# Operand sums of an FFN kernel made by GpSimd instead of VectorE, and the order of the first pair

**Profile.** How to read it: one execution, slowest core, us unless ns; L and a number is a source line. 1 busy time by engine, 2 the same in 40 slices (tenths; PEclk the granted TensorE clock), 3 DMA queues, 4 the chain that set the end, 5 groups by cost and what they waited for, 6 DMA issues and landing times.

```text
span 1623.9 us, 19843 instructions
## 1 busy us (share of the span) xinstructions
PE 1595.2 (98%) x7004; PEld 1300.8 (80%) x7004; DVE 1052.0 (65%) x1725; ACT 684.6 (42%) x1211; POOL 144.4 (9%) x241
## 2 busy tenths in 40 slices
PE   6899999999999999999998999999999999999999
PEld 5688888888888888877887888888888888888777
DVE  7876666666668986554547666666666787555432
ACT  6444344443445454443435344444434444444321
POOL 0010000000000132001100000000000000000011
PEclk9899999999999999999999999999999999999999
DMA  6243333333357655545543333333333754335342
GB/s 204 62 145 111 104 103 106 104 105 108 107 198 255 212 177 187 163 158 188 188 147 101 106 109 105 105 110 110 111 110 110 261 174 148 106 119 166 98 162 85
DMA packets 92613, 224.39 MB, mean 138 GB/s; under 512 B 12578, under 2 KB 14754, under 8 KB 92514
## 3 DMA queue, kind: packets, MB, share of 16 engines
q1 hardware_dynamic: 74994, 165.69, 32.5%
q0 software_dynamic: 17520, 57.42, 9.6%
HBM read 173.78 MB, written 49.28 MB: 137 GB/s over the span
## 4 chain that ended last, share of the span: by engine, by line
PE 97%; DVE 2%; SPq 0%; issue 0%; ACT 0%; DMA 0%; ACTq 0%; DVEq 0%
PE bank L1479 96%; DVE xr L974 0%; DVE w L974 0%; PE bank L1715 0%; SPq L403 0%; DMA raw<-in_a_gu 0%; DVE r_mv L1124 0%; ACT r_mv L644 0%; ACT w L644 0%; SPq L358 0%; DVE s_tmp L1010 0%; PE bank L1721 0%; DVE b_st L1054 0%; SPq L391 0%; ACT ev L644 0%
## 5 line engine op out<-in xcount | busy, mean ns | idle before, releaser
L1479 PE MATMUL bank<-xr,w 128*128 128x512 f32 x6232 | 1461.9, 391 | 25.1 <-DVE xr L974 13.5
L1479 PEld LDWEIGHTS bank<-xr,w 128*128 128x128 f32 x6232 | 1174.3, 189 | 277.5 <-ACT ev L644 12.4
L974 DVE TENSOR_TENSOR w<-raw,w 128x512 fp32r<-128x512 f32 (+1 forms) x266 | 180.5, 682 | 209.4 <-ACT w L644 209.1
L644 ACT ACTIVATE w<-raw 128x512 fp32r<-128x512 f32 (+1 forms) x266 | 164.3, 621 | 248.0 <-PE bank L1479 243.4
L974 DVE TENSOR_TENSOR w<-s_tmp,w 128x512 fp32r<-128x512 f32 x168 | 115.4, 688 | 183.3 <-ACT w L644 183.2
L644 ACT ACTIVATE ev<-bank 128x512 f32<-128x512 f32 x142 | 83.9, 597 | 251.8 <-PE bank L1479 251.5
L644 ACT ACTIVATE w<-s_tmp 128x512 fp32r<-128x512 f32 x168 | 104.9, 626 | 138.3 <-PE bank L1479 66.1
L974 DVE TENSOR_TENSOR xr<-x_tile,xr 128x512 fp32r<-128x512 f32 x216 | 151.9, 722 | 2.0 <-ACT xr L644 1.9
L644 ACT ACTIVATE xr<-x_tile 128x512 fp32r<-128x512 f32 x216 | 129.1, 617 | 4.2 <-DMA x_tile<-in_x_t 2.3
L974 DVE TENSOR_TENSOR w<-x_tile,w 128x512 fp32r<-128x512 f32 x100 | 75.1, 751 | 76.1 <-ACT w L644 75.1
L644 ACT ACTIVATE w<-x_tile 128x512 fp32r<-128x512 f32 x100 | 63.2, 632 | 143.0 <-PE bank L1479 143.0
(11 more groups left out here) (121 smaller groups left out, 895.4 us busy)
## 6 DMA issues: line engine op xcount, KB each, us to landing
raw<-in_w_stream SPq DMA_DIRECT2D x122, 512.0 KB, 3.9
x_tile<-op_d SPq DMA_DIRECT2D x140, 256.0 KB, 2.7
op_d<-t_tmp POOLq DMA_DIRECT2D x80, 256.0 KB, 3.0
op_d<-ev POOLq DMA_DIRECT2D x60, 256.0 KB, 2.3
x_tile<-in_w_stream SPq DMA_DIRECT2D x60, 256.0 KB, 4.3
raw<-in_w_stream SPq DMA_DIRECT2D x56, 256.0 KB, 3.5
b_raw<-in_b_gu SPq DMA_DIRECT2D x88, 128.0 KB, 2.6
x_tile<-in_x_t SPq DMA_DIRECT2D x32, 256.0 KB, 5.8
```

Of the source, the lines that this page charges most:

```text
L644: return ae.activation(dst, src, ACT.Copy)
L974: return ve.tensor_tensor(dst, src, high.bitcast(fp32), ALU.subtract)
L1479: return pe.matmul(ps, left, right, start=start, stop=stop, skip_group_check=True)
```

**Starting point.**

- median of 3 runs: 1623.95 us (1623.5 to 1625.99)
- profiled execution, its own time: 1625.73 us
- its span: 1623.9 us
- TensorE matmul busy: 1595.2 us, 98%
- VectorE busy: 1052.0 us, 65%
- ScalarE busy: 684.6 us, 42%
- GpSimd busy: 144.4 us, 9%
- mean granted clock: 0.995

**Reference program.**

```
gate = x @ W_gate.T + 0.5 * (x @ A_gate.T) @ B_gate.T
up   = x @ W_up.T   + 0.5 * (x @ A_up.T) @ B_up.T
act  = silu(gate) * up                       # 2752 columns
c    = act @ W_down.T + 0.5 * (act @ A_down.T) @ B_down.T
out  = x + c @ base_w.T + base_b + 2 * sum over the top 2 of 8 experts of w_e * (c @ A_e.T) @ B_e.T
```

**Patch.** Six edits. (1) The four differences of every two pairs are made by GpSimd, Y0-X0 ahead of the store of that tile, the other three in a row behind the store of Y[1] and ahead of their three stores; VectorE's functions and their calls go. ScalarE waits for `op_calc` once more before it reuses `ev` in the down projection. (2) In super 0 the raw inputs of k = 3 are loaded into `t_tmp`, so that their low parts have to wait for no sum, and VectorE makes these four low parts ahead of the four sums of k = 3. `p_high(0, 1)`, whose target shares memory with them, waits for their last readers. (3) VectorE makes the four T2 low parts ahead of the two p_low. (4) In pair 0 of super 0 the low part of tile op + 6 comes ahead of the four T4 low parts. (5) In pair 0 of both supers ScalarE copies Z ahead of the high parts op + 9 and op + 10. (6) In super 0 TensorE does adapters(0) ahead of remainder(1).

```diff
+        def plain_raw(s, b, kk):
+            return t_tmp[:, PLAIN.index(b)] if s == 0 and kk == HK - 1 else x_raw[b][kk]
...
         @block.gpsimd
         def _(pool):
+            def sums_even(s, fp):
+                n = FT * s + 2 * fp
+                pool.wait_ge(gated, 3 * n + 3)
+                pool.wait_ge(op_stored[S1], 16 * (PAIRS * s + fp))
+                if s + fp > 0:
+                    pool.wait_ge(op_calc, 4 * (PAIRS * s + fp))
+                pool.tensor_tensor(t_tmp[:, 0], Y[0], X[0], ALU.subtract).then_inc(op_calc, 1)
+
+            def sums_odd(s, fp):
...
+                pool.tensor_tensor(t_tmp[:, 1], Y[1], Y[0], ALU.subtract).then_inc(op_calc, 1)
+                pool.wait_ge(op_calc, step + 1)
+                pool.wait_ge(op_stored[S2], 16 * (PAIRS * s + fp))
+                pool.tensor_tensor(t_tmp[:, 2], Y[1], t_tmp[:, 0], ALU.subtract).then_inc(op_calc, 1)
+
+            def sums_last(s, fp):
...
+                pool.tensor_tensor(t_tmp[:, 3], X[1], t_tmp[:, 2], ALU.subtract).then_inc(op_calc, 1)
...
             def store_odd(s, fp):
                 n = FT * s + 2 * fp + 1
                 step = 4 * (PAIRS * s + fp)
+                sums_even(s, fp)
                 pool.wait_ge(op_calc, step + 1)
                 pool.dma_start(op_d[s, fp, S1], t_tmp[:, 0]).then_inc(op_stored[S1], 16)
...
                 pool.dma_start(op_d[s, fp, S4], Y[1]).then_inc(op_stored[S4], 16)
+                sums_odd(s, fp)
+                sums_last(s, fp)
                 for k, ph in ((2, S3), (3, S2), (4, A22)):
...
             def p_high(s, t):
                 ae.wait_ge(slab_used, s * OPS + O_AGU + t + 1)
+                if s == 0 and t == 1:
+                    ae.wait_ge(t_calc[T4], HK)
+                    ae.wait_ge(x_ready[B22], HK)
...
                 ae.activation(X[0], X[0], ACT.Silu).then_inc(silu_done, 1)
-                hi(op + 9)
-                hi(op + 10)
                 ae.wait_ge(slab_used, op + turn(0, S3) + 1)
...
                 rnd(Z, ps_a[0][:]).then_inc(copied, 1)
+                hi(op + 9)
+                hi(op + 10)
                 hi(op + 11)
...
+                            ae.wait_ge(op_calc, 4 * PAIRS * (s + 1))
...
             def x_plain(s, b, kk):
                 ve.wait_ge(xp_hi[b], HK * s + kk + 1)
-                if s == 0:
+                if s == 0 and kk < HK - 1:
...
             lo(4)
+            x_plains(0, 3)
             x_sums_first(3)
-            x_plains(0, 3)
...
+            for kk in range(HK):
+                x_sum(0, T2, kk)
             p_low(0, 0)
             p_low(0, 1)
-            for kk in range(HK):
-                x_sum(0, T2, kk)
...
                 r_low(s, 1)
+                lo(op + 6)
                 if s == 0:
                     for kk in range(HK):
                         x_sum(0, T4, kk)
-                lo(op + 6)
                 lo(op + 7)
...
-                    if i % 2 == 0:
-                        sums_odd(s, i // 2 - 1)
-
                     lo(op + 2)
...
-                    if i % 2 == 0:
-                        sums_last(s, i // 2 - 1)
-                    else:
-                        sums_even(s, i // 2)
...
                 remainder(0)
-                remainder(1)
                 if s > 0:
+                    remainder(1)
                     pe.wait_ge(out_evac, 2 * s * KT)
-                adapters(0)
-                adapters(1)
+                    adapters(0)
+                    adapters(1)
+                else:
+                    adapters(0)
+                    remainder(1)
+                    adapters(1)
```

More of the change, by code:

```diff
@@ L402, in x_plain @@
                 c, k = 2 * s + (b in (B12, B22)), kk + HK * (b in (B21, B22))
-                sp.dma_start(x_raw[b][kk], x_t[c, k]).then_inc(x_full[kk][b], 16)
+                sp.dma_start(plain_raw(s, b, kk), x_t[c, k]).then_inc(x_full[kk][b], 16)
             def x_plains(s, kk):
@@ L576, in _ @@
         def _(pool):
+            def sums_even(s, fp):
[6 more added lines that the diff above has]
+            def sums_odd(s, fp):
+                n = FT * s + 2 * fp + 1
+                step = 4 * (PAIRS * s + fp)
+                pool.wait_ge(rem_ready, 2 * s + 2)
+                pool.wait_ge(gated, 3 * n + 3)
+                pool.wait_ge(op_stored[S3], 16 * (PAIRS * s + fp))
+                pool.tensor_tensor(t_tmp[:, 1], Y[1], Y[0], ALU.subtract).then_inc(op_calc, 1)
[3 more added lines that the diff above has]
+            def sums_last(s, fp):
+                step = 4 * (PAIRS * s + fp)
+                pool.wait_ge(op_calc, step + 3)
+                pool.wait_ge(op_stored[A22], 16 * (PAIRS * s + fp))
+                pool.tensor_tensor(t_tmp[:, 3], X[1], t_tmp[:, 2], ALU.subtract).then_inc(op_calc, 1)
             def store_even(s, fp):
@@ L674, in x_plain @@
                 ae.wait_ge(x_full[kk][b], 16 * (s + 1))
-                rnd(xr[:, b, 0, kk], x_raw[b][kk]).then_inc(xp_hi[b], 1)
+                rnd(xr[:, b, 0, kk], plain_raw(s, b, kk)).then_inc(xp_hi[b], 1)
             def x_plains(s, kk):
@@ L1020, in x_plain @@
                 ve.wait_ge(xp_hi[b], HK * s + kk + 1)
-                if s == 0:
+                if s == 0 and kk < HK - 1:
                     ve.wait_ge(t_calc[T4 if b == B21 else T3], kk + 1)
                     ve.wait_ge(t_calc[T2 if b == B22 else T1], kk + 1)
-                low_part(xr[:, b, 1, kk], x_raw[b][kk], xr[:, b, 0, kk]).then_inc(x_ready[b], 1)
+                low_part(xr[:, b, 1, kk], plain_raw(s, b, kk), xr[:, b, 0, kk]).then_inc(x_ready[b], 1)
             def x_plains(s, kk):
@@ L1032, in x_sums_first @@
                     ve.wait_ge(x_full[kk][b], 16)
-                b11, b12, b21, b22 = (x_raw[b][kk] for b in PLAIN)
+                b11, b12, b21, b22 = (plain_raw(0, b, kk) for b in PLAIN)
                 ve.tensor_tensor(x_raw[T1][kk], b12, b11, ALU.subtract).then_inc(t_calc[T1], 1)
@@ L1063, in b_lora @@
                 low_part(lora_lo, b_raw[:], b_st[:]).then_inc(b_ready, 1)
[L1065 to L1088, removed]
             def op_low(s, m):
```

**Predicted.** TensorE, busy 98% of the span, was taken as the bound, with late copies of Z its main removable wait. Gains of 8.3 us in super 0 and 5.2 in super 1 sum to 13.5, giving 1610.5 us; range 1606.5 to 1617.0.

**Outcome.** Change in run time: -0.8%.

The changed kernel takes 1611.66 us (median of 4 runs, 1611.09 to 1611.87), the kernel before 1623.72 beside it: ratio 0.992, interval 0.9905 to 0.9935. It is 12.1 us faster between medians.

What follows compares the result with a forecast made beforehand.

Steps and rivals of the forecast that it cites:

- A22 is late because Z's copy is: Pair 0, both supers: ScalarE copies Z behind two high parts waiting for VectorE; A22 starts 7.32 and 4.23 us late.
- Super 0, 8.3 us; super 1, 5.2: Gain expected by A22 of pair 1 in each super, from an earlier VectorE row and slack at Z's copy.
- The signs for super 1: Trace times expected in super 1: A22 of pair 0 near 859, b_entry(2) near 868, A22 of pair 1 near 881.
- One difference costs the tight row 1.1 us: VectorE's unbroken work before b_entry(2): GpSimd's Y0-X0 lengthens one VectorE instruction there by 1.1 us.
- The steady pairs cost nothing: Later pairs: three GpSimd blocks, 3.3 us, fit the 5.2 us slack before TensorE takes the act low parts; cost 0.
- The start, 2.1 us: Start of super 0: T2 low parts fill VectorE's 2.08 us wait before p_low, moving its row 2.1 us earlier; bounds 0 and 2.5.
- "no term of the sum needs" the clock: TensorE's start in super 0: filling its gap and keeping the clock, 1.8 + 1.6 us, is only cover; VectorE's row sets pair 0.
- From the profiled execution to the median: Whole kernel: 13.5 us off the profiled 1625.73 gives 1612.2; against the median 1623.95, 1.8 lower, it gives 1610.5.
- The clock did not fall in pairs 0 and 1: Rival: short TensorE waits there lower the clock again, costing 2.7 us in each super; 1615.9 us, chance 0.15.
- TensorE's own bound: Rival, pairs 0 and 1: GpSimd's first difference misses VectorE's row, so TensorE gains 10.7 + 5.3 = 16.0 us; 1608.0, chance 0.13.
- the slower rival: At act low parts before the small matmuls, GpSimd's blocks delay TensorE every two pairs: 16 us lost, 1626.5, chance 0.05.

Runs made afterwards that it cites:

- the further moves: Changed kernel with edit 1 undone, plus add_fifth, add_gate(1), Y[1]'s and Z's copies moved earlier in pairs 0 and 1: 1609.3 us; with edit 1 kept, 1610.89.
- start undone: Changed kernel with edits 2, 3 and 6 undone, edits 1, 4 and 5 kept: 1612.97 us, ratio 0.9925.

**Why the prediction was right, and where it was off.**

Forecast 1610.5 us, range 1606.5 to 1617.0; measured 1611.66. Step by step:

- *A22 is late because Z's copy is.* Shown: edit 5 alone has a ratio of 0.9927, the whole change 0.992. It brought 12.5 us and was expected to bring 12.6.
- *Super 0, 8.3 us; super 1, 5.2.* 8.7 and 5.4 in the first trace, 8.3 and 5.6 in the second. The two ends of each super's row, TensorE 10.7 us ahead of before at pair 1 (10.8 measured) and VectorE only 7.4 (b_entry(2) ends 7.6 earlier), stood as computed. The signs for super 1 (A22 near 859, b_entry(2) near 868, A22 of pair 1 near 881) left out what super 0 gains: all of super 1 lies 8.7 us earlier, and they stand at 850.03, 858.71 (held until about 859.8) and 872.12.
- *One difference costs the tight row 1.1 us.* b_entry(2) takes 1.79 instead of 0.75, 1.04. Its price in the end is 1.3 us for both supers, and taking back just these two gives as much.
- *The steady pairs cost nothing.* Right; the low parts of the act tiles move 2.6 us, not 3.3, towards their deadline. But edit 1 gives nothing on the kernel before and costs 1.3 us in the changed one, and a difference takes GpSimd 1.30 to 1.67 us, VectorE 0.69. The Trainium skill (GPSIMD Engine Reference, 4.1 Engine selection) keeps such work on VectorE; these numbers agree with it.
- *The start, 2.1 us, and "no term of the sum needs" the clock.* This step failed in part. In the kernel before, VectorE's row begins with the wait for p_high, p_high with the end of TensorE's remainders, and that with the clock near 20 us. When the clock holds, the T4 low parts start at 51.87 in a kernel whose start was not edited; when it falls, at 53.68. Nor was edit 6 mere cover: without it, in an execution in which the clock fell, VectorE stopped for 1.67 us later in the row, and the T4 low parts started at 53.80. So edits 2, 3 and 6 are worth 2.1 us against an execution in which the clock fell and about 0.9 (an estimate, see above) against one in which it did not. Edits 2 and 3 were not timed apart from each other.
- *From the profiled execution to the median.* The same cause. The sum gave 1612.2 by the profiled execution's own time, and its counterpart took 1611.87. Subtracting the same 13.5 from the median gave 1610.5, 1.2 too low. In the kernel before, of the nine runs beside the changed kernel, those with a mean clock of 0.997 took 1622.7 to 1623.4 us, those at 0.996 1624.2 to 1625.9, and those at 0.995 1625.6 to 1626.4; the profiled one, 0.995 and 1625.73, was of those in which more of the time ran at the lower clock. All runs of the changed kernel have a mean clock of 1.0, so less is gained against the median than against that execution. That the clock held near 20 us in the faster runs of the kernel before is argued from these means and from the trace of edit 5 alone; no trace of such a run was taken.
- *Rivals.* The clock did not fall in pairs 0 and 1, with four waits of 0.4 to 1.0 us there. TensorE's own bound was not reached: taking the GpSimd block away gains 1.3 and the further moves 1.2 more, 2.6 in all, where that rival had 2.5 below the forecast. At the slower rival's place TensorE has no wait in the changed kernel, nor with the odd differences made twice.

**What to carry to other kernels.**

When an engine that is not the bottleneck gives the bottleneck a copy it needs, look at what stands ahead of that copy in program order: two lines moved behind it brought 12.5 of 1625 us. Relieving an engine at 65% brought nothing by itself, and an instruction moved to GpSimd is not gone from VectorE: ask what it will hold there, and keep it out of a row on which TensorE hangs. A profiled execution may lie above the median of its kernel: compare its granted clock with that of the other runs, count a gain against its own time, and ask what of it exists only in such runs.

**What was not expected of the hardware.**

- A GpSimd subtraction of two SBUF tiles holds a VectorE instruction that also reads two from SBUF until about its own end (0.69 becomes 1.77); so much was priced from the earlier trace rows. New is that two subtractions that did not wait for each other held one VectorE instruction through both, 3.43 us; where each waited for the one before it, VectorE got one instruction in after each. So 80 differences of 0.69 moved off VectorE left it busy 41 us longer, not shorter.
- The gap of TensorE near 17 us differs from one execution to the next. In the traces in which it was 1.81 us (the kernel before), 2.02 (start undone), 2.30 (edit 6 undone) and 2.67 (edit 1 alone), the granted clock fell to 0.50 behind it; in the trace of edit 5 alone, with 1.45, it did not. Runs of one kernel differ by some 2 us with it. In the changed kernel the gap was gone in one trace and 0.90 in the other, and all nine runs have a mean clock of 1.0. Whether the length of the gap alone decides is not shown.
